# Softmax denominators inverted in compact form inside the attention loops, and a later place for the moves of the one-pass attention

**Profiler page.** One profiled execution on the slowest core, in us unless ns is written; L12 is line 12 of the kernel. 1 busy time (PEld: TensorE's weight loads), 2 busy tenths in 40 slices (PEclk: granted clock), 3 DMA queues, 4 the chain that ended last, 5 costly groups with the idle time before them and its releaser, 6 DMA issues. The chain is left out here.

```text
span 2987.0 us, 46980 instructions
## 1 busy us (share of the span) xinstructions
PE 2362.2 (79%) x18323; PEld 968.0 (32%) x18426; DVE 1835.7 (61%) x3278; ACT 1490.1 (50%) x3040; POOL 228.2 (8%) x336
## 2 busy tenths in 40 slices
PE   5797888887876599886433556999999999858998
PEld 2463454435352233241222321222222222223333
DVE  4443766566664677526998248888888886323333
ACT  3354555445454367743000042777777777843333
POOL 2001211030301022200000020000000000000000
PEclk8999999989998699987555676999999999978999
DMA  3311000000001411000000011000000000010000
GB/s 115 69 34 57 1 1 1 1 29 1 1 1 43 135 23 23 12 29 1 3 3 3 2 65 49 12 1 12 12 12 12 1 12 1 1 57 0 0 1 14
DMA packets 33738, 63.46 MB, mean 21 GB/s; under 512 B 8172, under 2 KB 11669, under 8 KB 32365
## 3 DMA queue, kind: packets, MB, share of 16 engines
q1 hardware_dynamic: 33516, 60.45, 7.3%
HBM read 39.98 MB, written 19.92 MB: 20 GB/s over the span
## 5 line engine op out<-in xcount | busy, mean ns | idle before, releaser
L1170 ACT ACTIVATE arena<-psum 128x512 f32<-128x512 f32 (+1 forms) x1472 | 770.5, 593 | 302.2 <-PE psum L699 198.8
L1478 DVE TENSOR_REDUCE m_part<-psum 128x2 f32<-128x1024 f32 (+1 forms) x640 | 744.2, 1205 | 132.4 <-PE psum L666 114.2
L699 PE MATMUL psum<-arena 128*128 128x512 bf16 (+3 forms) x1593 | 454.2, 352 | 30.7 <-ACT arena L1170 11.5
L728 PE MATMUL psum<-arena 128*32 128x512 f32 (+3 forms) x3392 | 385.6, 538 | 19.3 <-ACT arena L1170 8.5
L666 PE MATMUL psum<-arena 24*128 24x512 bf16 (+4 forms) x1664 | 295.3, 370 | 64.6 <-DVE m_part L1478 28.6
L699 PEld LDWEIGHTS psum<-arena 128*128 128x128 bf16 x1696 | 131.4, 97 | 441.8 <-ACT arena L1170 292.6
L948 PE MATMUL psum<-arena 64*32 64x32 bf16 x6144 | 63.1, 190 | 180.9 <-issue 96.2
L1864 DVE TENSOR_TENSOR arena<-psum,arena 128x512 f32<-128x512 f32 x128 | 88.5, 692 | 184.2 <-ACT arena L1382 184.2
L1382 ACT ACTIVATE arena<-psum,arena 128x512 f32<-128x512 f32 x128 | 87.8, 687 | 170.3 <-PE psum L1030 170.3
L666 PEld LDWEIGHTS psum<-arena 24*128 24x128 bf16 (+1 forms) x1664 | 72.4, 92 | 284.2 <-issue 155.6
L1903 POOL TENSOR_TENSOR arena<-arena 128x512 f32<-128x512 f32 x64 | 112.3, 1754 | 649.9 <-DVE arena L1589 649.9
(11 more groups left out here) (250 smaller groups left out, 3346.0 us busy)
## 6 DMA issues: line engine op xcount, KB each, us to landing
parts<-arena SPq DMA_DIRECT2D x72, 256.0 KB, 3.3
arena<-parts SPq DMA_DIRECT2D x64, 192.0 KB, 5.6
arena<-parts SPq DMA_DIRECT2D x64, 96.0 KB
arena<-in_f_w SPq DMA_DIRECT2D x2, 2048.0 KB
arena<-arena SPq DMA_DIRECT2D x128, 4.0 KB
arena<-in_f_tab SPq DMA_DIRECT2D x1, 2048.0 KB
arena<-in_f_qk SPq DMA_DIRECT2D x2, 1024.0 KB
arena<-in_f_up SPq DMA_DIRECT2D x1, 2048.0 KB
```

What stands on the lines that cost most here:

```text
L699: mm = pe.matmul(dst[:, at:at + q1 - q0], keys_of(r, True, slot, c, slice(kt * P, (kt + 1) * P)), B.Q[a.key_rows(r, True), slot, c, base + ...
L728: mm = pe.matmul(dst[r, q0:q1], B.V[:, b, g, kt, r], p, start=first and k == 0, stop=last and k == len(segs) - 1, skip_group_check=True)
L1170: act.activation(B.PT[:, n % 8, 0:cols], bank[a.logit_banks[n % len(a.logit_banks)]][:, 0:cols], ACT.Exp, scale=a.scale) \
L1478: dve.tensor_reduce(row[:, h0:h1 + 1:h1 - h0], score_ring[r % 2].rearrange("p (r x) -> p r x", r=2)[:, :, 0:x1 - x0], AX_X, ALU.max).then_ ...
```

**Timings so far.**

- median of 3 runs: 2995.31 us (2989.35 to 2996.79)
- profiled execution: 2988.75 us, span 2987.0 us
- busy over the span: PE 2362.2 (79%), DVE 1835.7 (61%), ACT 1490.1 (50%), POOL 228.2 (8%)
- 233 to 268 us (post of a0): PE 31.36 busy, DVE 12.99, ACT 20.94 of 35.00, clock 1.00
- 341 to 414 us (one of four one-pass attentions): PE 56.39 busy, DVE 48.65, ACT 42.91 of 73.00, clock 0.98
- 2573 to 2670 us (post of a3): PE 73.11 busy, DVE 44.81, ACT 67.41 of 97.00, clock 0.93

**Task.**

```python
# layers 0 and 1 (0: causal with a window of 64; 1: causal)
attn = jax.nn.softmax(scores, axis=-1)
out = jnp.einsum('bhqk,bhkd->bhqd', attn, v)
return out @ w_o
# layer 3: no mask, two halves
o = o_first - lam * o_second          # each with its own softmax denominator
o = o * rsqrt(mean(square(o)) + eps) * w * (1 - LAMBDA_INIT)
return o @ w_proj.T + b_proj
# feed-forward of layer 0, twice: a windowed attention with 8 heads of 64, then a gated MLP
attn = jax.nn.softmax(sim, axis=-1)
out = jnp.einsum('bhwij,bhwjd->bhwid', attn, bv)
```

**Change tried.** After each step of a narrow-head attention the four denominator rows are gathered by DMA from `B.o` into a tile of 64 partitions x 64, inverted there by one VectorE reciprocal (for a3's second half also multiplied by the negated lambda), written to DRAM, and read back spread over 32 partitions each. The step's output is then multiplied by that: by GpSimd in a0 and a3 (the last step by VectorE), by VectorE in a1. In a3 the same place adds the halves and squares the sum. `post` keeps the output projection and a3's norm, in which the projection now comes one block late. In the one-pass attention `moved` comes last in each turn of the loop. The matrix `denrow` goes.

```diff
+        last = [(k + 1) * len(self.items) // self.steps + 1 for k in range(self.steps)]
+        self.after_rows = {i: k for k, i in enumerate(last)}
+        at = 6 if halves == 2 else 3 if window else 5
+        self.invert_at = {(i + 1, at): k for k, i in enumerate(last) if i + 1 < len(self.items)}
+        self.even_at = {(i + 1, 14): k for k, i in enumerate(last) if i + 1 < len(self.items)} if sieve else {}
+        self.per_even = 4 if halves == 2 else 1
...
+            b.den, b.inv = c.f32(64)[0:64 * a.halves, :], c.f32(64)[0:64 * a.halves, :]
+            b.spread = c.f32(a.halves * SEQ).rearrange("p (h t) -> p h t", h=a.halves)
...
+                def denominators(s):
+
+                    b, g = divmod(s, 4)
+                    t = slice(b * SEQ, (b + 1) * SEQ)
+                    sp.wait_ge(*e["taken"]((s + 1) * a.fills * len(a.items) // a.steps))
+                    for h in range(a.halves):
+                        sp.dma_start(B.den[64 * h:64 * h + 64, :], B.o[8:P:32, h, g, t]).then_inc(po["den"].sem, 16)
+                    sp.wait_ge(*po["inv"](a.halves * (s + 1)))
+                    for h in range(a.halves):
+                        sp.dma_start(dens[s % 2, h], B.inv[64 * h:64 * h + 64, :]).then_inc(po["out_den"].sem, 16)
+                    sp.wait_ge(*po["out_den"](16 * a.halves * (s + 1)))
+                    if s >= 1:
+                        sp.wait_ge(*po["norm"](a.per_even * s))
+                    for h in range(a.halves):
+                        sp.dma_start(B.spread[:, h, :], dens[s % 2, h].unsqueeze(1).broadcast_to((4, 32, SEQ))).then_inc(po["back"].sem, 16)
...
                         fill(s + a.slots - 1)
+                    if i in a.after_rows:
+                        denominators(a.after_rows[i])
+                for i, s in a.after_rows.items():
+                    if i >= len(a.items):
+                        denominators(s)
...
+        def even(eng, a, B, s):
+
+            po = POST[a.name]
+            b, g = divmod(s, 4)
+            t = slice(b * SEQ, (b + 1) * SEQ)
+            eng.wait_ge(*po["back"](16 * a.halves * (s + 1)))
+            for h in range(a.halves):
+                eng.tensor_tensor(B.o[:, h, g, t], B.o[:, h, g, t], B.spread[:, h, :], ALU.mult).then_inc(po["norm"].sem, 1)
+            if a.halves == 2:
+                eng.wait_ge(*po["norm"](4 * s + 2))
+                eng.tensor_tensor(B.o[:, 0, g, t], B.o[:, 0, g, t], B.o[:, 1, g, t], ALU.add).then_inc(po["norm"].sem, 1)
+                eng.wait_ge(*po["norm"](4 * s + 3))
+                eng.tensor_tensor(B.o[:, 1, g, t], B.o[:, 0, g, t], B.o[:, 0, g, t], ALU.mult).then_inc(po["norm"].sem, 1)
...
             def post(a, e, B, wo):
 
-                i = 0
-                for n in range(BLOCKS):
-                    for hg in range(a.halves * 4):
-                        h, g = divmod(hg, 4)
-                        if i >= 2:
-                            pe.wait_ge(*e["log"](i - 1))
-                        pe.matmul(bank[i % 2], R["denrow"][:, :], B.o[:, h, g, blk(n)], start=True, stop=True) \
-                          .then_inc(e["den"].sem, 1)
-                        i += 1
-                for n in range(BLOCKS):
+                def projected(n):
                     if a.halves == 2:
-                        for g in range(4):
-                            k = 4 * n + g
-                            pe.wait_ge(*e["sq"](k + 1))
-                            if k >= 2:
-                                pe.wait_ge(*e["log2"](k - 1))
-                            pe.matmul(bank[4 + k % 2], R["blk32"][:, :], B.o[:, 1, g, blk(n)], start=True, stop=True) \
-                              .then_inc(e["ms"].sem, 1)
                         pe.wait_ge(*e["on"](4 * n + 4))
-                    else:
-                        pe.wait_ge(*e["norm"](4 * n + 4))
                     if n >= 2:
                         pe.wait_ge(*e["s"](n - 1))
                     for g in range(4):
                         mm = pe.matmul(bank[2 + n % 2], wo[:, g, :], B.o[:, 0, g, blk(n)], start=(g == 0), stop=(g == 3))
                     mm.then_inc(e["out"].sem, 1)
+
+                for n in range(BLOCKS):
+                    pe.wait_ge(*e["norm"](a.per_even * 4 * (n // SB + 1)))
+                    if a.halves == 2:
+                        for g in range(4):
+                            k = 4 * n + g
+                            if k >= 2:
+                                pe.wait_ge(*e["log"](k - 1))
+                            pe.matmul(bank[4 + k % 2], R["blk32"][:, :], B.o[:, 1, g, blk(n)], start=True, stop=True) \
+                              .then_inc(e["ms"].sem, 1)
+                        if n >= 1:
+                            projected(n - 1)
+                    else:
+                        projected(n)
+                if a.halves == 2:
+                    projected(BLOCKS - 1)
...
                 for u in range(UNITS):
-                    if u >= 2:
-                        moved(u - 2)
                     n = 256 if u >= 2 else P
                     act.wait_ge(*e["low"](u + 1))
                     if u >= 4:
@@ -1120,6 +1158,8 @@
                         for c in range(2):
                             act.activation(BF.P[:, u % 4, r, c * 256:c * 256 + n], score_ring[u % 2][:, r * BL + c * 256:r * BL + c * 256 + n], ACT.Exp,
                                            bias=BF.low[:, u, r, c:c + 1], scale=8.0, accum_out=BF.sum[:, u, r, c:c + 1]).then_inc(e["probs"].sem, 1)
+                    if u >= 2:
+                        moved(u - 2)
                     if u % 2 == 0 and u >= 4:
...
             def post(a, e, B, bias=None):
-                i = 0
-                for n in range(BLOCKS):
-                    for hg in range(a.halves * 4):
-                        act.wait_ge(*e["den"](i + 1))
-                        if i >= 2:
-                            act.wait_ge(*e["norm"](i - 1))
-                        act.activation(B.PT[:, i % 2, :], bank[i % 2], ACT.Ln).then_inc(e["log"].sem, 1)
-                        act.wait_ge(*e["log"](i + 1))
-                        act.activation(B.PT[:, i % 2, :], B.PT[:, i % 2, :], ACT.Exp, scale=-1.0).then_inc(e["inv"].sem, 1)
-                        i += 1
-                for n in range(BLOCKS):
-                    if a.halves == 2:
-                        for g in range(4):
-                            k = 4 * n + g
-                            act.wait_ge(*e["od"](k + 1))
-                            act.activation(B.o[:, 1, g, blk(n)], B.o[:, 0, g, blk(n)], ACT.Square).then_inc(e["sq"].sem, 1)
-                        for g in range(4):
-                            k = 4 * n + g
-                            act.wait_ge(*e["ms"](k + 1))
-                            if k >= 4:
-                                act.wait_ge(*e["on"](k - 3))
-                            act.activation(B.PT[:, 4 + k % 4, :], bank[4 + k % 2], ACT.Ln, bias=eps[:, 0:1]).then_inc(e["log2"].sem, 1)
-                            act.wait_ge(*e["log2"](k + 1))
-                            act.activation(B.PT[:, 4 + k % 4, :], B.PT[:, 4 + k % 4, :], ACT.Exp, scale=-0.5).then_inc(e["rstd"].sem, 1)
+                def result(n):
                     act.wait_ge(*e["out"](n + 1))
                     if bias is None:
                         act.activation(sT[:, blk(n)], bank[2 + n % 2], ACT.Copy).then_inc(e["s"].sem, 1)
                     else:
                         act.activation(sT[:, blk(n)], bank[2 + n % 2], ACT.Identity, bias=bias).then_inc(e["s"].sem, 1)
+
+                for n in range(BLOCKS):
+                    if a.halves == 2:
+                        for g in range(4):
+                            k = 4 * n + g
+                            act.wait_ge(*e["ms"](k + 1))
+                            if k >= 8:
+                                act.wait_ge(*e["on"](k - 7))
+                            act.activation(B.PT[:, k % 8, :], bank[4 + k % 2], ACT.Ln, bias=eps[:, 0:1]).then_inc(e["log"].sem, 1)
+                            act.wait_ge(*e["log"](k + 1))
+                            act.activation(B.PT[:, k % 8, :], B.PT[:, k % 8, :], ACT.Exp, scale=-0.5).then_inc(e["rstd"].sem, 1)
+                        if n >= 1:
+                            result(n - 1)
+                    else:
+                        result(n)
+                if a.halves == 2:
+                    result(BLOCKS - 1)
...
                 for u in range(UNITS):
-                    if u >= 2:
-                        moved(u - 2)
                     n = 256 if u >= 2 else P
                     dve.wait_ge(*e["scored"](u + 1))
                     dve.tensor_reduce(BF.top[:, u].rearrange("p r c -> p (r c)"), score_ring[u % 2].rearrange("p (rc x) -> p rc x", rc=4)[:, :, 0:n],
@@ -1450,12 +1482,15 @@
                        .then_inc(e["low"].sem, 1)
                     if u >= 1:
                         even(u - 1)
+                    if u >= 2:
```

(54 more changed lines are left out.)

**After the run.** Run time stayed within half a per cent, down by 0.44%.

| | before | after |
|---|---|---|
| median, six runs each | 2995.53 us | 2981.58 us (2978.64 to 2984.37) |
| ratio | | 0.9956, 95% interval 0.9943 to 0.9969 |
| span of the profiled execution | 2987.0 us | 2982.4 us, clock 0.877 |

The kernel became 0.44% faster, some 14 us, where 111 us were forecast. The stages end in barriers, so their lengths in the two traces can be set side by side. A step is the work on four heads; the tail is the time from the last step's last copy out of PSUM to the start of the next stage.

A forecast was written before the change was run, and what follows sets the result against it. ScalarE was taken to bound the removed `post` work, VectorE and TensorE the one-pass units. Narrow-head stages 74 + 30 - 38 = 66 us, plus 45, gave about 111 us saved: likeliest 2884 us, between 2850 and 2922.

The forecast's parts named there:

- the earlier steps are hidden, as GpSimd is mostly idle: Narrow-head attentions: denominator work of all steps before the last costs no time; only tails were charged, 38 us.
- My strongest case for a slower kernel: SyncE and VectorE reciprocal waits stall every narrow-head step about 6 us, denser TensorE work lowers clock; near 3020 us; slower 0.02.
- The tails: After each narrow-head attention's last step: DMAs at 2.83 us, small operations, products; about 11 us in a0 and a1, 16 in a3.
- The stages behind the attentions: `post`: removing ScalarE's Ln and Exp of 64 blocks saves 74 us; a3's norm overlapping the projection saves some 30.
- The one-pass attention: Moves last let transposes run beside the reduction: unit 4.55 to 3.75 us, over some 56 units 45 us less.

**Why the prediction was wrong, point by point.**

The forecast was 2884 us, between 2850 and 2922; the median is 2981.58 us, against 2995.53 before (ratio 0.9956). The direction was right, the size was not: of 128 us saved, 121 came back in the three narrow-head attentions, where 38 were expected.

**Main cause: VectorE met DMAs that had not landed, in the middle of its work (wrong step of the prediction: "the earlier steps are hidden, as GpSimd is mostly idle").** I asked whether the engine for the products had room, and not at which point of its fixed order VectorE would need the gathered denominators, nor what stood ahead of the gather in SyncE's fixed order. The reciprocal sits early in VectorE's first pass of a step. The gather that feeds it is issued behind the refill of queries and keys, which waits until the second pass gives a buffer free. So VectorE stood 6.4 to 6.8 us in each of four middle steps of a0 and 7.5 to 8.4 us in each of four of a1, 58 us in all; the scores in PSUM were not taken in that time, and TensorE came nearly to a stop (0.96 us busy of 3.70). These steps went from 18.3 to about 25 us and from 29.1 to about 38 us, 63 us in all; the few us beyond the waits go with VectorE's own new reciprocal and product in a1 (1.8 us a step, a term the sum did not have). With the gather issued ahead of the refill the kernel took 2940.5 us and a0's steps were 18.3 us again. With the reciprocal merely taken later in VectorE's order and every DMA where it was, it took 2932.0 us. Both leave the added traffic and GpSimd's products in place, so neither of these is the cause. Of the 35 us in a1, 22 stay with the first and 10 with the second: there the product is VectorE's too, and it waits for the broadcast. My strongest case for a slower kernel named this very stall, at about 6 us in every step; it came in 8 of the 24 steps, and I gave it no share in the likeliest time. The same case had TensorE's clock fall because its work grows denser. Over such a step of a0 the granted clock was indeed 0.86, against 1.00 before, but the low stretch (0.53 over 6.3 us) follows the time in which TensorE stood.

**The tails: right mechanism, undersized (38 us forecast, 57.8 measured).** A tail is the way of the last step's denominators through gather, reciprocal, store, broadcast and product, between the last copy out of PSUM and the next stage. I took each of the three DMAs at some 3 us, the time of one DMA to DRAM. Gather and store took 2.0 and 1.8 us in the last step of a3, but the broadcast 12.7 us for 1 MB, at 91 GB/s with a DMA share of 0.24 of sixteen engines; in a0 and a1 half of it took 7.7 and 7.9 us. It was written as four rows times 32 copies. Issued as four DMAs of 32 copies each, the same bytes ran at a share of 0.65, the three tails came to 36.7 us together and the kernel to 2962.8 us (ratio 0.9910 to the kernel before, where the change as built had 0.9956). This fits what the Trainium skill states in "DMA: Bandwidth & Descriptors", section "Why a DMA increments its semaphore by 16 and not by 1": on each side the slowest dimension that is not 1 counts, and the DMA runs on the largest number of engines up to 16 that divides both. By that rule an outer dimension of four gives four engines and one of 32 gives sixteen, and the trace agrees: 0.24 is a quarter of sixteen, and the pieces reached 0.94. In a0 the slow broadcast of the last step but one also kept the last gather waiting, 8.4 us. Without store and broadcast in the last step (that step then multiplied by older inverses) the kernel took 2948.2 us and the tails were 13.5, 3.6 and 8.4 us.

**The stages behind the attentions: right mechanism, oversized (104 us forecast, 91 measured).** They lost Ln and Exp of 64 blocks at 1.15 us each, and a3's norm overlaps the projection. In a0 and a1 the stage fell by 15.0 and 15.4 us instead of 18.4. TensorE comes out of a tail in which it stood idle (21 us in a0), and the granted clock over the projection of a0 is 0.84, where it was 1.00: its 32 matmuls take 16.7 us and in a1 16.3, against 13.9 before. Busy times over the projection, first in the kernel before, then after the change (stretch, its us, busy PE, PEld, DVE, ACT, POOL, granted clock, DMA share, GB/s):

```profile
252.80:266.00 13.20, 12.55 (x30) 5.26 (x28) 0.86 (x2) 2.99 (x5) 0.00 (x0) 1.00 0.00 0
```

```profile
280.20:284.50 4.30, 4.30 (x5) 1.84 (x6) 0.00 (x0) 0.00 (x0) 0.00 (x0) 0.50 0.00 0
280.20:297.60 17.40, 16.71 (x32) 7.04 (x32) 0.00 (x0) 2.39 (x4) 0.00 (x0) 0.84 0.00 0
```

In a3 the stage came to 33.3 us, not 94.3; the norm and projection return every 7.44 us instead of the 5.3 that I took from ScalarE alone, since ScalarE, among other waits, stands 1.51 us in each block until the projection has left TensorE.

**The one-pass attention, where the copies out of PSUM moved to the end of each turn: right mechanism, oversized (45 us forecast, 36.5 measured in the stages).** The moves no longer wait for the transposes, which now run beside the reduction. The unit went from 4.55 to 3.86 us instead of the 3.75 forecast; in the stage read, every other unit now waits 0.84 us for TensorE's scores. The moves alone, put into the kernel before, gave 2957.1 us, 36 us less (ratio 0.9891). So this small part is more than the whole gain; the denominators as built cost about 20 us, though they took 91 us out of the stages behind.

**What to carry to other kernels.**

Work that is taken off the path and fed by DMA is hidden only if, at the point of its in-order engine where it is awaited, every leg has landed: follow the legs through the issuing queue too, with what stands ahead of them and what that waits for. When a wait is found there, moving the consumer later in its own order can be as good as moving the DMA. A broadcast whose outer dimension is small should be looked at by its DMA share before its bytes are blamed, and each barrier behind such a round trip shows its whole length.

**What the runs showed that I had not expected.**

- A 1 MB broadcast from DRAM written with an outer dimension of four ran at 91 GB/s and a DMA share of 0.24; in pieces of 32 rows at 164 GB/s and 0.65, its issues included. The 91 GB/s are two DMAs in flight together; one alone in a0 ran at 100 GB/s and 0.26.
- A gather of 16 KB issued 0.6 us behind a 512 KB broadcast landed only 8.4 us later, against 2.0 us in the last step of a3, where nothing was ahead of it.
- After an idle tail of 21 us TensorE's granted clock over the next 17.4 us was 0.84, with 0.50 in the first 4.3 us. In the kernel before, where TensorE worked up to them, the same 32 matmuls ran at 1.00. That cost 2.8 us in a0 and 2.4 us in a1. With a1's tail cut to 3.7 us (no store and broadcast in its last step) the 32 matmuls still took 15.9 us at 0.88.
- Over a step of a0 in which VectorE waited 6.4 us and TensorE nearly stopped, TensorE's granted clock was 0.86, against 1.00 over such a step before the change.
